# Self-attention stacks of a decoder layer: parts written side by side in DRAM, and the order of the first splits

**Trace summary.** How to read it: one execution, slowest core, us unless ns; L and a number is a source line. 1 busy time by engine, 2 the same in 40 slices (tenths; PEclk the granted TensorE clock), 3 DMA queues, 4 the chain that set the end, 5 groups by cost and what they waited for, 6 DMA issues and landing times.

```text
span 803.4 us, 14854 instructions
## 1 busy us (share of the span) xinstructions
PE 763.1 (95%) x4436; PEld 626.8 (78%) x4436; DVE 540.0 (67%) x1960; ACT 438.1 (55%) x1476; POOL 385.2 (48%) x448
## 2 busy tenths in 40 slices
PE   6779899999998898999999999999999999999997
PEld 6667677776876666888888888888888888888874
DVE  5756665665564577776776776676676676676765
ACT  3776767766766844354354344344344444444556
POOL 4554444544444427544554554554554554553411
PEclk9989999999999999999999999999999999999999
DMA  7783323323322141302103112112112112100002
GB/s 250 241 201 97 111 94 93 115 83 112 115 86 96 53 131 40 105 27 93 40 27 93 40 29 91 40 30 90 40 35 85 40 39 81 40 14 1 16 1 105
DMA packets 64702, 62.75 MB, mean 78 GB/s; under 512 B 4688, under 2 KB 50912, under 8 KB 64624
## 3 DMA queue, kind: packets, MB, share of 16 engines
q1 hardware_dynamic: 64144, 60.67, 24.6%
q0 software_dynamic: 480, 1.14, 0.5%
HBM read 46.06 MB, written 15.73 MB: 77 GB/s over the span
## 4 chain that ended last, share of the span: by engine, by line
PE 78%; ACT 7%; DVE 6%; issue 3%; DMA 2%; SPq 1%; POOL 1%; ACTq 0%; DVEq 0%; POOLq 0%
PE bank L1331 10%; PE bank L1333 10%; PE bank L1332 10%; PE bank L1665 7%; PE bank L1661 7%; PE bank L1662 7%; PE bank L1599 7%; PE bank L1339 5%; ACT exps L658 4%; PE bank L1445 3%; PE bank L1694 2%; PE bank L1691 2%; PE bank L1692 2%; PE bank L1319 2%; PE bank L1436 1%
## 5 line engine op out<-in xcount | busy, mean ns | idle before, releaser
L496 POOL TENSOR_TENSOR probs<-exps,rsums 128x256 f32<-128x256 f32 x256 | 162.7, 649 | 151.7 <-DVE rsums L976 145.8
L658 ACT ACTIVATE exps<-neg_scores,neg_max 128x128 f32<-128x128 f32 x512 | 199.5, 394 | 23.5 <-DVE neg_max L968 22.3
L883 ACT CAST pT_h<-bank 128x512 fp32r<-128x512 f32 x64 | 37.4, 584 | 137.5 <-PE bank L1339 137.5
L1331 PE MATMUL bank<-xn2T_l,wq_h 128*128 128x512 f32 x256 | 106.1, 414 | 0.0
L887 ACT CAST oT_h<-bank 128x512 fp32r<-128x512 f32 x64 | 37.6, 587 | 115.2 <-PE bank L1694 115.2
L1661 PE MATMUL bank<-wo_l,oT_h 128*128 128x512 f32 x256 | 100.4, 392 | 0.0
L1333 PE MATMUL bank<-xn2T_h,wq_l 128*128 128x512 f32 x256 | 100.3, 392 | 0.0
L1332 PE MATMUL bank<-xn2T_h,wq_h 128*128 128x512 f32 x256 | 99.9, 390 | 0.0
L1662 PE MATMUL bank<-wo_h,oT_h 128*128 128x512 f32 x256 | 99.7, 389 | 0.0
L658 ACT ACTIVATION_READ_ACCUMULATOR exps<-neg_scores,neg_max 128x1 f32 x512 | 97.7, 191 | 0.0
L560 POOL TENSOR_TENSOR Q<-ra,rb 128x512 f32<-128x512 f32 x64 | 82.8, 1294 | 13.0 <-DVE rb L1174 13.0
(11 more groups left out here) (175 smaller groups left out, 1673.3 us busy)
## 6 DMA issues: line engine op xcount, KB each, us to landing
ring<-in_L_xattn_Wq SPq DMA_DIRECT2D x32, 256.0 KB, 2.8
ring<-in_L_xattn_Wo SPq DMA_DIRECT2D x32, 256.0 KB, 2.6
q_stack<-q_split SPq DMA_DIRECT2D x48, 128.0 KB, 2.5
k_cross<-kxT SPq DMA_DIRECT2D x8, 512.0 KB, 3.2
v_cross<-vx SPq DMA_DIRECT2D x8, 512.0 KB, 2.9
k_g<-k_cross SPq DMA_DIRECT2D x8, 512.0 KB, 4.0
v_in<-v_cross SPq DMA_DIRECT2D x8, 512.0 KB, 5.4
X<-in_x SPq DMA_DIRECT2D x8, 256.0 KB, 7.0
```

The lines of the kernel that those rows point to most:

```text
L496: nc.gpsimd.tensor_tensor(probs[:, i, h], exps[:, i, h], rsums[:, i, h].unsqueeze(2).to_broadcast([P, UH // 2, P]), ALU.mult)\
L658: last = nc.scalar.activation(exps[:, i, h, :], neg_scores[:, i, h, :], ACT.Exp, bias=neg_max[:, i, h:h + 1], scale=-1.0, accum_out=sums[: ...
L1331: nc.tensor.matmul(ps, a_h, b_l, start=(first and t == 0), stop=False)
```

**Timings so far.**

| what | value |
|---|---|
| median of 3 runs | 807.83 us (807.67 to 809.0) |
| profiled execution, its own time | 805.15 us |
| profiled execution, span | 803.4 us |
| PE busy | 763.1 us (95%) |
| VectorE, ScalarE, GpSimd busy | 540.0, 438.1, 385.2 us |
| mean granted TensorE clock | 0.99 of full speed |
| DMA queue used by SyncE | 60.67 MB, 24.6% of 16 engines' span |

**Computes.**

```python
def attn(x, Wq, Wk, Wv, Wo):              # 32 heads of 16, 8 groups of keys and values
    q, k, v = heads(x @ Wq, 32), heads(x @ Wk, 8), heads(x @ Wv, 8)
    q, k = rope(q), rope(k)
    k_h, v_h = repeat(k, 4), repeat(v, 4)
    scores = einsum('bhqd,bhkd->bhqk', q, k_h) / sqrt(16)
    p = softmax(where(causal, finfo.min, scores))
    return merge(p @ v_h) @ Wo
x = x + attn(layernorm(x), ...)           # self-attention
x = x + xattn(layernorm(x), ctx, ...)     # cross-attention, 32 heads of 128
x = x + ffn(layernorm(x), ...)            # router and mixed expert biases
```

**Change tried.** The parts are laid side by side in DRAM at the time of writing, each high part that occurs twice being written twice: three writes of 128 rows for the keys and three for the queries. One read brings the keys of a row and two the queries. The keys' DRAM tensor has blocks of zeros in it, which are written once, from the cleared query stack. In row 0 ScalarE and VectorE split the first weight ahead of the transposed row's parts, and TensorE does fewer idle products (`keep_busy`) before and after the first transposition.

```diff
+PART = 2 * SD
+K_ROW = 2 * P
+K_PAIR = 3 * PART * K_ROW + 2 * P
-    q_split = nc.dram_tensor("q_split", (2, P, GH * P), F32, kind="Internal").ap()
-    k_split = nc.dram_tensor("k_split", (2, P, P), F32, kind="Internal").ap()
+    q_rows = nc.dram_tensor("q_rows", (NG // 2, PART, 3, GH * P), F32, kind="Internal").ap()
+    k_rows = nc.dram_tensor("k_rows", (NG // 2, K_PAIR), F32, kind="Internal").ap()
...
+            k_stacked = bass.AP(k_rows.tensor, k_rows.offset, [[K_ROW, 3 * PART], [K_PAIR, NG // 2], [1, 2 * P]])
             def keys_out(r):
-                for part, (high_or_low, ready) in enumerate(((kT_h, kT_hs), (kT_l, kT_ls))):
+                for high_or_low, ready, parts in ((kT_h, kT_hs, (0, 1)), (kT_l, kT_ls, (2,))):
                     sp.wait_ge(ready, ONE + r + 1)
-                    sp.dma_start(k_split[part], as_read(high_or_low[:])).then_inc(k_out, 16)
+                    for part in parts:
+                        own_blocks = bass.AP(k_rows.tensor, k_rows.offset + part * K_ROW,
+                                             [[K_PAIR // 2, NG], [3 * K_ROW, SD], [1, P]])
+                        sp.dma_start(own_blocks, as_read(high_or_low[:])).then_inc(k_out, 16)
             def queries_out(r):
-                for part, (high_or_low, ready) in enumerate(((qT_h, qT_hs), (qT_l, qT_ls))):
+                for high_or_low, ready, parts in ((qT_h, qT_hs, (0, 2)), (qT_l, qT_ls, (1,))):
                     sp.wait_ge(ready, ONE + r + 1)
-                    sp.dma_start(q_split[part], as_read(high_or_low[:]).rearrange("p j t -> p (j t)")).then_inc(q_out, 16)
+                    for part in parts:
+                        sp.dma_start(q_rows[:, :, part, :].rearrange("c x n -> (c x) n"),
+                                     as_read(high_or_low[:]).rearrange("p j t -> p (j t)")).then_inc(q_out, 16)
             def stack_keys(r):
-                sp.wait_ge(k_out, 32 * (r + 1))
+                sp.wait_ge(k_out, 48 * (r + 1))
                 sp.wait_ge(s_ready, ONE + max(r - 1, 0) * NU)
-                for part, of in enumerate(K_PARTS):
-                    for e in range(2):
-                        a = part * PART + e * SD
-                        sp.dma_start(as_read(k_stack[a:a + SD, r % 2, :, e * P:(e + 1) * P]),
-                                     k_split[of].rearrange("(c e d) t -> e d c t", e=2, d=SD)[e])\
-                            .then_inc(k_stack_in, 16)
+                sp.dma_start(as_read(k_stack[0:3 * PART, r % 2]), k_stacked).then_inc(k_stack_in, 16)
             def stack_queries(r, i):
...
-                for part, of in enumerate(Q_PARTS):
-                    sp.dma_start(as_read(q_stack[part * PART:(part + 1) * PART, :, 2 * i:2 * i + 2, :]),
-                                 q_split[of].rearrange("(c x) (j t) -> x c j t", x=PART, t=P)[:, :, 2 * i:2 * i + 2, :])\
-                        .then_inc(q_stack_in[i], 16)
+                sp.dma_start(as_read(q_stack[0:3 * PART, :, 2 * i:2 * i + 2, :]).rearrange("x c j t -> x c (j t)"),
+                             q_rows[:, :, :, i * 2 * P:(i + 1) * 2 * P].rearrange("c x part n -> (x part) c n")).then_inc(q_stack_in[i], 16)
...
+            sp.wait_ge(stack_zero, 1)
+            sp.dma_start(k_stacked, as_read(q_stack[0:3 * PART, 0:2]).rearrange("x c j t -> x (c j t)")\
+                         .rearrange("x (c t) -> x c t", c=NG // 2)).then_inc(k_zeroed, 16)
             sp.wait_ge(stack_zero, 2)
+            sp.wait_ge(k_zeroed, 16)
             keys_out(0)
...
             spread_of(0, 1, 1)
+            split_high1(range(0, 1))
             take_xnT(0)
-            split_high1(range(0, 4))
+            split_high1(range(1, 4))
...
+            split_low1(range(0, 1))
             low_xnT(0)
-            split_low1(range(0, 3))
+            split_low1(range(1, 3))
...
-            keep_busy(7)
+            keep_busy(2)
             turn_x(0)
-            keep_busy(10)
+            keep_busy(9)
```

More of the change, by code:

```diff
@@ L203, in decoder @@
                                                                      "kT_ls"))
-        stack_zero, k_out, q_out = sem("stack_zero"), sem("k_out"), sem("q_out")
+        stack_zero, k_zeroed, k_out, q_out = sem("stack_zero"), sem("k_zeroed"), sem("k_out"), sem("q_out")
         k_stack_in, q_stack_in = sem("k_stack_in"), [sem("q_stack_in0"), sem("q_stack_in1")]
@@ L243, in decoder @@
         TABLE_ROWS = {5: (0, 2), 6: (2, 4), 7: (4, 6)}
-        Q_PARTS, K_PARTS, PART = (0, 1, 0), (0, 0, 1), 2 * SD
         SLOTS = NB * NU
@@ L341, in stack_queries @@
             def stack_queries(r, i):
-                sp.wait_ge(q_out, 32 * (r + 1))
+                sp.wait_ge(q_out, 48 * (r + 1))
                 if r:
                     sp.wait_ge(s_ready, ONE + (r - 1) * NU + 4 * i + 4)
-                for part, of in enumerate(Q_PARTS):
-                    sp.dma_start(as_read(q_stack[part * PART:(part + 1) * PART, :, 2 * i:2 * i + 2, :]),
-                                 q_split[of].rearrange("(c x) (j t) -> x c j t", x=PART, t=P)[:, :, 2 * i:2 * i + 2, :])\
-                        .then_inc(q_stack_in[i], 16)
+                sp.dma_start(as_read(q_stack[0:3 * PART, :, 2 * i:2 * i + 2, :]).rearrange("x c j t -> x c (j t)"),
+                             q_rows[:, :, :, i * 2 * P:(i + 1) * 2 * P].rearrange("c x part n -> (x part) c n")).then_inc(q_stack_in[i], 16)
@@ L385, in stacks_read @@
             def stacks_read(r):
-                sp.wait_ge(k_stack_in, 96 * r)
-                sp.wait_ge(q_stack_in[0], 48 * r)
-                sp.wait_ge(q_stack_in[1], 48 * r)
+                sp.wait_ge(k_stack_in, 16 * r)
+                sp.wait_ge(q_stack_in[0], 16 * r)
+                sp.wait_ge(q_stack_in[1], 16 * r)
+            sp.wait_ge(stack_zero, 1)
+            sp.dma_start(k_stacked, as_read(q_stack[0:3 * PART, 0:2]).rearrange("x c j t -> x (c j t)")\
+                         .rearrange("x (c t) -> x c t", c=NG // 2)).then_inc(k_zeroed, 16)
             sp.wait_ge(stack_zero, 2)
+            sp.wait_ge(k_zeroed, 16)
             keys_out(0)
@@ L695, in take_kT @@
                 act.wait_ge(kT_ps, ONE + r + 1)
-                act.wait_ge(k_out, 32 * r)
+                act.wait_ge(k_out, 48 * r)
                 nc.scalar.copy(kT_h[:], bank[6][:, 0:P]).then_inc(kT_hs, 1)
@@ L700, in take_qT @@
                 act.wait_ge(qT_ps, ONE + r + 1)
-                act.wait_ge(q_out, 32 * r)
+                act.wait_ge(q_out, 48 * r)
                 nc.scalar.copy(qT_h[:], bank[7][:].rearrange("p (j t) -> p j t", j=GH)).then_inc(qT_hs, 1)
@@ L1038, in low_kT @@
                 dve.wait_ge(kT_hs, ONE + r + 1)
-                dve.wait_ge(k_out, 32 * r)
+                dve.wait_ge(k_out, 48 * r)
                 low(kT_l[:], bank[6][:, 0:P], kT_h[:]).then_inc(kT_ls, 1)
@@ L1415, in scores @@
                     pe.wait_ge(stack_zero, 2)
-                    pe.wait_ge(k_stack_in, 96 * (r + 1))
-                    pe.wait_ge(q_stack_in[0], 48 * (r + 1))
+                    pe.wait_ge(k_stack_in, 16 * (r + 1))
+                    pe.wait_ge(q_stack_in[0], 16 * (r + 1))
                 if u == 4:
-                    pe.wait_ge(q_stack_in[1], 48 * (r + 1))
+                    pe.wait_ge(q_stack_in[1], 16 * (r + 1))
                 for b in range(2):
```

**Forecast.** TensorE was taken to set the pace from about 60 us, leaving gains only in row 0's start: 3 us there plus some tenths for the 0.8 us wait, 3.3 us off, giving 804.5 us, range 801.8 to 807.2.

**Outcome.** New time over old: 1.0064, so slower.

| | before | changed |
|---|---|---|
| median, four runs each | 807.75 us (806.95 to 809.0) | 811.88 us (810.94 to 813.77) |
| profiled execution, its own time | 805.15 us | 810.94 us |
| span of the profiled execution | 803.4 us | 809.1 us |
| granted TensorE clock, mean | 0.99 | 0.992 |

The ratio is 1.0064, with a 95% interval of 1.0037 to 1.0091, which is 3.0 to 7.4 us; the medians lie 4.1 us apart. The changed kernel is slower.

The account below looks back on a forecast made before the run.

Parts of the forecast that it names:

- The step that failed: Rows 1 to 7: cheaper reads bring close to nothing, as TensorE is busy 17.80 of 18 us and waits once, 0.8 us.
- The step on SyncE: SyncE's stack reads: issuing six query reads takes 2.80 us, one and two reads perhaps 1.3 us, so stacks come earlier.
- The step on row 0's start: Row 0 before TensorE is fed: earlier first-weight split and fewer idle products bring the value copy 3.0 us earlier, lasting to the end.
- ScalarE's split of the fourth weight: Row 0: next bound, waiting for its transfer until 13.81 and ending at 14.86, so the value copy gains at most 3.0 us.
- hold up nothing: Row 0's start: stacks and the weight loads behind them come earlier by more than the rest, so they delay nothing.
- The named way to a slower end: Row 0's start: TensorE clock of 0.73 over 20 us costs 5.4 us, leaving 810.2 us; chance of slower overall 0.08.

**Why the prediction was wrong.**

The prediction was 804.5 us, 3.3 us faster. The kernel took 811.88 us, slower by 0.64% (0.37 to 0.91%).

The main cause of the slowdown is the order in which SyncE issues the transfers of a row. In rows 2 to 7 the query writes stand behind the keys' read, which is now a single one of 384 KB. They had landed 2.06 us after their last issue on average and now take 4.07 us, so the query read is issued 1.6 us later in the row. TensorE then waits for the query stack at the first scores of each of these six rows, 7.0 us in all against 1.0 us before. With the query writes issued ahead of the key read, and all bytes, shapes and counts left alone, every one of these waits vanished and the kernel took 804.38 us, 0.44% less than the kernel before (0.20 to 0.68%).

The step that failed is the first: that the cheaper reads bring close to nothing in rows 1 to 7, because TensorE was busy 17.80 of 18 us and waited for the stacks once, for 0.8 us, in the first 140 us. Those numbers show that nothing could be won there. They don't show what could be lost. The stack arrived just in time: in rows 2, 3, 6 and 7 it landed 0.1 to 1.0 us before TensorE came to it, and in rows 4 and 5, past those 140 us, TensorE already waited 0.25 and 0.79 us. A chain with so little slack was made 0.7 to 2.1 us longer in each of these rows, and a reading of waits alone can't see that coming.

The step on SyncE, that shorter issues bring the stacks earlier, was right in its own number and wrong in what follows from it. It counted the issue of the reads and put the third write and the landing of the writes at nothing. Issuing the query reads fell from 2.80 to 0.84 us, and a key read takes 0.33 us in place of six that take 2.85. But with the slow issue of six small reads, three of them had landed in row 4 when the query writes came, and 96 KB were left; one read of 384 KB, issued at once, was in front of them instead. With the keys changed alone, the same two query writes as before landed after 3.55 us on average instead of 2.06; whether that comes from the issue at one go or from the doubled bytes stays open. With the queries changed alone, three writes instead of two landed after 2.20, but the last of them was issued 0.8 us later. In the net the keys' half put the query read off by 0.6 us and the queries' half by 0.9 us. Both kernels had the new start too, and took 808.05 and 807.98 us. The Trainium skill, DMA: Bandwidth & Descriptors, section Queues, rings and completion order, says that each DMA engine takes the descriptors of a ring in the order they were put there; the 3.55 against 2.06 us agrees with it. In row 4 of the changed kernel the key read landed at 147.64 us and the query writes behind it from 147.94 to 149.50.

The step on row 0's start, 3.0 us from the first weight's earlier split and fewer idle products, had about the right size when alone and was lost when combined. With only the splits and the idle products changed the kernel took 804.77 us against 807.36 us, 2.6 us less by the medians (0.12 to 0.66% by the ratio). In the changed kernel the value copy came 1.33 us earlier, where the prediction had 3.0, bounded by ScalarE's split of the fourth weight. That split was no bound: it ended at 14.31 us and the copy started at 16.53. The idle products were: their 18 passes held TensorE from 7.92 to 11.68 us, so that the first query product waited nearly 2 us for its turn. They took 209 ns each, where the 20 passes before had taken 122 ns.

That the stacks "hold up nothing" failed in row 0 too. The first scores waited 3.66 us for the query stack and started at 30.57 us, where they had started at 29.04, and at 26.64 with the start changed alone. The place of the keys' read isn't the cause there, as row 0's query writes go ahead of it in both kernels. The query read was issued at 24.19 us and landed 6.3 us later, where it took 3.6 us in row 4; the keys' read was still under way, and the loads of the next weights followed at 25.08. At the last scores of row 2 the changed kernel was 1.9 us behind the kernel with the start alone, at those of row 7 it was 7.0 us behind (277.29 against 270.25). So most of the loss arises in rows 3 to 7. How much of row 0's part reaches the end stays open: with the query writes first, row 0's scores started at 29.32 us, and the time was still that of the start alone.

The named way to a slower end, a granted clock of 0.73 over the 20 us of row 0's start, didn't happen as named, and the mean clock was 0.992 against 0.990. (With 3.3 us taken off, its 5.4 us would have led to 809.9 us and not to 810.2.) Two smaller things did happen. The idle products ran at about half their later pace up to 11.1 us, where that had ended at 9.7 us before. And from 30 to 35 us, behind the wait at row 0's first scores, the granted clock was 0.67; from 40 to 55 us it was 1.00, where the kernel before had 0.89, 0.77 and 0.66 in three stretches of 5 us. About 1.5 us of the 5.7 us between the two profiled spans lies at a lower clock in the last 30 us, where no instruction was changed.

**What to carry to other kernels.**

Before fewer and larger transfers replace many small ones, find the deadline of what is issued behind them on the same queue. Where an engine already waits some tenths of a microsecond for it, as here 0.25 and 0.79 us, the slack is zero. A large read that nobody needs yet then belongs behind the writes that somebody waits for: that order alone took every wait for the stack away here. A view of waits shows what can be won, not what can be lost: for that, add up the chain from producer to consumer and compare it with the time at which the consumer arrives.

**What the runs showed of the hardware.**

- One transfer can cost more to issue than another of the same size: nearly all key writes into the strided layout took 0.57 to 0.59 us each on SyncE, nearly all plain key writes before 0.32 to 0.44 us (two of these took 1.0 and 1.4 us).
- The write of zeros, 384 KB behind the first weights, took 10.2 us to land. It hardly delayed the first key write of the changed kernel, since it had landed at 18.21 us and the keys' high part was ready at 18.18. In the kernel with the query writes first, the keys' high part was ready at 17.54, the zeros landed at 18.68, and the first key write waited about 1.1 us for them.
- Query reads as one transfer of 384 KB landed after a median of 4.3 us, as three of 128 KB after 2.5 us each. Counted from the first issue to the first scores of row 4 the two were equal, 3.72 and 3.75 us.
- The granted clock differed between two kernels where TensorE had been idle equally long. Windows of the changed kernel and of the kernel with the query writes first (us, busy of PE, PEld, DVE, ACT, POOL with counts, clock, DMA share, GB/s):

```profile
45.00:50.00 5.00, 2.05 (x16) 1.60 (x15) 3.81 (x17) 2.97 (x11) 4.29 (x3) 1.00 0.85 235
50.00:55.00 5.00, 4.86 (x39) 3.99 (x40) 2.32 (x19) 4.15 (x18) 2.37 (x4) 1.00 0.72 192
```

```profile
45.00:50.00 5.00, 2.00 (x14) 1.50 (x18) 3.10 (x18) 3.81 (x17) 3.04 (x3) 0.81 0.64 195
50.00:55.00 5.00, 5.00 (x26) 3.71 (x27) 1.38 (x11) 2.94 (x13) 2.45 (x4) 0.51 1.05 307
```

  After 2.05 and 2.00 of 5 us busy, one went on at full clock and finished 39 products in the next 5 us, the other at half and finished 26. Row 1's first scores started at 56.43 and 57.70 us; the second kernel was nevertheless ahead from the first scores of row 4 on (152.58 against 153.24 us).
